# Eight-core transformer layer: the last four w2 blocks of the second column pair are multiplied from the tile in which they are made

### What is the reference?

```python
def absmean_quant(w):
    scale = jnp.mean(jnp.abs(w))
    mask = (jnp.abs(w) >= scale * 0.7).astype(w.dtype)
    return jnp.sign(w) * mask
...
h = jax.nn.gelu(jnp.einsum('bsd,fd->bsf', x, w1_q) + b1, approximate=False)
out = jnp.einsum('bsf,df->bsd', h, w2_q) + b2      # d = 2048, f = 8192
...
x = _layernorm(x + _L0_attn_ref(x, ...), axis=-1)
x = _layernorm(x + _L0_ffn_ref(x, ...), axis=-1)
```

### What does the change do?

For `k == 7` of the second pair the blocks are no longer stored to `w2p1` and loaded into `R3`: `b_raw(7, i, 1)` is now the place in `MC` where ScalarE has written them. Its three sums are stored and loaded as before. TensorE's wait at step 35 counts one load where it counted two, and also waits for ScalarE's last value of `k = 7`. In `load_next` the waits for the sums now come ahead of those for the blocks.

```diff
     def b_raw(k, i, pair=0):
         if pair == 1 and k == 0:
             return ma8[:, 2 * i * KB:2 * (i + 1) * KB]
+        if pair == 1 and k == 7:
+            return mc8[:, 2 * i * KB:2 * (i + 1) * KB]
...
         def load_next(k):
+            e.wait_ge(d_ds[0], 16 * (2 * k + 2))
+            e.wait_ge(d_ds[1], 16 * (k + 1))
+            if k == 7:
+                return
             for i in range(4):
                 e.wait_ge(cs_signal(k, i), n_cs(k))
-            e.wait_ge(d_ds[0], 16 * (2 * k + 2))
-            e.wait_ge(d_ds[1], 16 * (k + 1))
...
         def store_block(k, i, cv):
+            if k == 7:
+                return
             e.wait_ge(a_cv, n_cv(k, cv))
...
             if n == 8 and i == 0:
-                e.wait_ge(d_bn[s], 32)
+                e.wait_ge(d_bn[s], 32 if s < 3 else 16)
+                if s == 3:
+                    e.wait_ge(a_cv, n_cv(7, V3R))
```

### Where does the old version spend its time?

How to read it: one execution, slowest core, us unless ns; L and a number is a source line. 1 busy time by engine, 2 the same in 40 slices (tenths; PEclk the granted TensorE clock), 3 DMA queues, 4 the chain that set the end, 5 groups by cost and what they waited for, 6 DMA issues and landing times.

```text
span 2355.8 us, 32564 instructions; the slowest of 8 cores (2333.9 to 2355.8 us)
## 1 busy us (share of the span) xinstructions
PE 2296.3 (97%) x10852; PEld 1048.3 (45%) x10852; DVE 1401.3 (59%) x1733; ACT 1067.0 (45%) x1307; POOL 744.8 (32%) x538
## 2 busy tenths in 40 slices
PE   6999999999999999999999999999999999999998
PEld 2444444444444444444444444434444444444443
DVE  2322344444566667666778878679876653654454
ACT  0134677743333466666566666614775760000000
POOL 3000000003443444545677776505434430000000
PEclk9999999999999999999999999999999999999999
DMA  9997898797765899999677777696888989555443
GB/s 170 201 222 211 193 206 199 163 243 232 250 246 193 229 290 276 283 291 285 220 244 236 238 252 244 192 286 211 278 258 248 281 263 325 209 194 192 153 158 125
DMA packets 127555, 541.14 MB, mean 230 GB/s; under 512 B 13216, under 2 KB 45984, under 8 KB 85280
## 3 DMA queue, kind: packets, MB, share of 16 engines
q1 hardware_dynamic: 59760, 348.72, 49.2%
q0 software_dynamic: 26048, 124.27, 21.1%
q10 hardware_dynamic: 41584, 66.07, 7.7%
HBM read 477.67 MB, written 98.57 MB: 245 GB/s over the span
## 4 chain that ended last, share of the span: by engine, by line
PE 88%; DMA 5%; DVE 3%; issue 2%; ACT 1%; SPq 1%; POOL 0%; ACTq 0%; DVEq 0%; POOLq 0%
PE PB L1061 29%; PE PB L1192 25%; PE PB L988 9%; PE PB L1025 9%; PE PB L962 4%; PE PB L955 4%; PE PB L921 2%; DMA R<-w2p 2%; PE PB L1052 2%; DMA MB<-w2h 1%; PE PB L1161 1%; DMA MA<-w2h 1%; DMA R<-xb 1%; PE PB L1004 1%; PE PB L977 1%
## 5 line engine op out<-in xcount | busy, mean ns | idle before, releaser
L1061 PE MATMUL PB<-R,RW 128*128 128x512 bf16 x2400 | 537.6, 379 | 0.0
L1192 PE MATMUL PB<-R 128*128 128x512 fp8e4 x1760 | 411.8, 381 | 5.0 <-DMA R<-w2p 5.0
L1061 PEld LDWEIGHTS PB<-R,RW 128*128 128x128 fp8e4 x2400 | 235.0, 98 | 283.5 <-issue 1.0
L1192 PEld LDWEIGHTS PB<-R 128*128 128x128 bf16 x1760 | 172.9, 98 | 215.3 <-issue 10.0
L820 POOL TENSOR_TENSOR RW<-MC 128x1024 fp8e4<-128x1024 fp8e4 x120 | 257.0, 2174 | 10.1 <-DVE MC L1324 5.9
L1061 PE MATMUL PB<-R,MC 128*128 128x512 bf16 x960 | 230.0, 383 | 9.0 <-DVE RW L1430 9.0
L988 PE MATMUL PB<-R,MB 128*128 128x512 bf16 x1024 | 231.1, 379 | 0.0
L1192 PE MATMUL PB<-RW,R 128*128 128x512 fp8e4 x832 | 197.8, 379 | 0.6 <-DVE R L1501 0.6
L1453 DVE TENSOR_TENSOR R<-R 128x2048 bf16<-128x2048 bf16 x56 | 73.6, 1315 | 204.6 <-PE PB L1192 167.7
L1606 ACT ACTIVATE MB<-MB 128x1024 f32<-128x1024 f32 x108 | 113.5, 1054 | 125.9 <-DMA MB<-w2h 123.9
L988 PEld LDWEIGHTS PB<-R,MB 128*128 128x128 bf16 x1024 | 100.1, 98 | 120.7
(11 more groups left out here) (183 smaller groups left out, 3402.1 us busy)
## 6 DMA issues: line engine op xcount, KB each, us to landing
MA<-w1h SPq DMA_DIRECT2D x125, 1024.0 KB, 7.6
R<-hd SPq DMA_DIRECT2D x64, 1024.0 KB, 6.8
MB<-w2h SPq DMA_DIRECT2D x108, 512.0 KB, 7.9
MA<-w2h POOLq DMA_DIRECT2D x32, 1024.0 KB, 8.1
MB<-w2h SPq DMA_DIRECT2D x19, 1024.0 KB, 5.8
R<-xb POOLq DMA_DIRECT2D x32, 512.0 KB, 70.1
x1s<-R POOLq DMA_DIRECT2D x16, 1024.0 KB, 6.5
hd<-RW ACTq DMA_DIRECT2D x64, 256.0 KB, 6.0
```

The lines of the kernel that those rows point to most:

```text
L1061: ins = e.matmul(PB[m_bank(u, i)], w[:, dc * 128:(dc + 1) * 128], x[:, dc * 512:(dc + 1) * 512], start=(dc == 0), stop=(dc == 7))
L1192: ins = e.matmul(PB[z_bank(n, i)], a, w[:, j * 512:(j + 1) * 512], start=(s == 0 and kk + j == 0), stop=(s == 3 and kk + j == 4))
```

### How fast was the old version?

| | us |
|---|---|
| time, median of 3 runs | 2353.42 |
| the 3 runs | 2347.95 to 2389.35 |
| the profiled execution | 2357.33 |
| its slowest core's span (core 4) | 2355.8 |
| spans of the 8 cores | 2333.9 to 2355.8 |
| TensorE matmul busy, core 4 | 2296.3 (97%) |
| DMA, mean over the span | 230 GB/s |

### What did the forecast say?

TensorE was taken to bound the kernel nearly everywhere; 5.02 us of idle time and 1.43 us of slower matmuls, together 6.4 us, were to go, giving 2347 us, range 2339 to 2356 us.

### What happened to the run time?

The edit hardly moved the run time (-0.33%).

The changed kernel takes 0.9967 of the time of the kernel before (95% interval 0.9951 to 0.9983): 2343.33 and 2339.60 us against 2347.66 to 2353.42 us. The profiled execution took 2343.33 us, its spans 2325.7 to 2341.8 us.

What follows compares the result with a forecast made beforehand.

Steps and rivals of the forecast that it cites:

- 5.02 us of idle time ahead of step 35: Ahead of step 35 on core 4, TensorE's idle time waiting for the load of k = 7: all 5.02 us go.
- 1.43 us for 32 matmuls at a lower clock behind it: Behind that wait, 32 matmuls took 8.50 us against 7.07 us undisturbed; without the pause 1.43 us should go too.
- The only place where the moved blocks can be felt is the wait for the load: Just ahead of the last unbroken 350.40 us of matmuls, only step 35's wait for k = 7 feels the change.
- after that nothing downstream waits: After step 35's wait nothing later in the kernel waits, so what is won, together 6.4 us, stays.
- 1 MB less is about 2.7 us for each transfer: On full DMA engines at 384 GB/s, each transfer removed saves about 2.7 us; all queued behind comes up to 5 us earlier.
- The sums are needed 5 us earlier; at most a short wait.: Ahead of step 35's fourth product, sums of k = 6 and 7 are needed some 5 us earlier; at most a short wait.
- Reading in place brings no wait.: At step 35, ScalarE wrote the blocks at about 1944 us, over 40 us before use, so no wait.
- The other side: Pause moves to the load of k = 6 or the sums, adding about 6 us: 2360 us; over 2% slower had 0.02.

### Why was the prediction right, and what it saw too narrowly?

**The main cause.** The change saves 7.7 us of TensorE's time in the stage of steps 32 to 39, the first two passes of the second pair, mean of the eight cores (105.4 us before, 97.7 us after, 96.7 us without any pause), because it takes 2 MB off DMA engines that have no time left there (a share of 0.96 to 1.02 on core 4 before, from 1920 us until step 36), so that all loads behind come earlier. That TensorE doesn't wait for this one load isn't the cause: with the store and the load put back but used by nobody the stage took 104.7 us and the whole kernel 1.0012 (0.9995 to 1.0029) of the time before. The kernel before without the store and the load of *other* blocks, those of k = 6, and with TensorE's wait for the load of k = 7 kept, took 0.9970 (0.9950 to 0.9989), the same gain as the change's 0.9967. Each half counts: with the load alone put back the stage took 101.9 us, with the stores alone 101.3 us. One thing stays open for the load: SyncE issues in order, and the load of k = 7 also held it, for about 1.4 us on core 4; the runs don't separate that from the time of the DMA engines. The stores, which GpSimd issues, leave SyncE's program as it is.

**The size.** The prediction was 6.4 us less, 2347 us in all; the kernel became 0.33% faster, about 7.8 us, with 2343.33 and 2339.60 us. Its sum was taken from core 4: 5.02 us of idle time ahead of step 35, and 1.43 us for 32 matmuls at a lower clock behind it. Both terms came out on that core: step 34 with the pause fell from 17.27 to 12.09 us and step 35 from 13.52 to 12.09 us. Over all cores the same two terms are larger: TensorE's waits fell by 5.6 us in the mean (6.2 to 0.7 us), and the slower matmuls behind them by 2.1 us (2.4 to 0.3 us). Core 4's stage was the shortest of the eight (103.3 us; the others 103.4 to 107.5 us). Core 4 had the longest span for what happened ahead of step 32, not for what happened here.

**"The only place where the moved blocks can be felt is the wait for the load", "after that nothing downstream waits".** These are the steps that failed. They hold for core 4. On cores 1, 5 and 7 TensorE waited only 0.7 to 1.7 us for the load and then 4.0 to 5.7 us at step 36, where VectorE stood for the rows of z, in which it sums up the output and whose loads were queued behind those of w2. The change shortens that wait too, from 4.0 to 5.7 us down to none on cores 1 and 5 and 1.3 us on core 7. And something downstream does wait after the change: on cores 0 and 3, whose pauses ahead of step 35 are gone, the wait at step 36 grew from none to 1.1 and from 0.9 to 2.4 us. The sum came out near from a mechanism told too narrowly, which is luck in part: the wait that the chain shows is one of several at which the same queue is late.

**"1 MB less is about 2.7 us for each transfer", store and load alike.** Borne out as a price in waits: put back alone, the load raised TensorE's waits in the stage by 3.1 us and the stores raised them by 2.7 us, mean of the eight cores. As a price in time it is low, 4.2 and 3.7 us, since slower matmuls follow some of the pauses; each of these differences has an error of about 0.9 us, so load and stores can't be told apart. The rate was chosen with some luck: 384 GB/s is that of a window behind the wait, and at 280 GB/s, core 4's rate from 1955 to 1965 us before, 1.05 MB would take 3.7 us. With the stores alone put back, the last was issued 64 us before the end of the wait on core 7. The Trainium skill, "DMA: Bandwidth & Descriptors", section "Issuing engines are not separate DMA queues", says that DMAs started by the scalar, sync and gpsimd engines run on the same 16 DMA engines and interleave. The trace agrees: stores that GpSimd issues lengthened the stage by 3.7 us, through waits for loads that SyncE issues.

**"The sums are needed 5 us earlier; at most a short wait."** (The sums of blocks of k = 6 and 7, loaded behind the blocks and used in the fourth product of step 35.) Right: step 35 takes 12.08 to 12.13 us on all cores after the change. It was close: with the load put back and unused, the sums were what TensorE waited for on six of the eight cores (1.0 to 2.8 us).

**Reading in place brings no wait.** Right: step 35 reads from the tile `MC` at 1.03 us for four matmuls, as elsewhere.

**The other side**, a pause moved to the load of k = 6 or to the sums with the time at 2360 us, didn't come about with the change, since bytes were taken away. With both transfers put back unused, the pause did move to the sums on core 4 (4.9 us), and the gain was gone.

**Idle time and clock.** Of the 8.7 us above the undisturbed stage before, TensorE's waits are 6.2 us, mean of the eight cores; the rest, 2.4 us, is slower matmuls behind the pauses. On core 1 before, four matmuls took 1.86 us behind a pause of 5.56 us and 1.03 us ahead of it. The granted clock was at the lower of its two levels of 1.2 and 2.4 GHz, 0.50, from 1991 to 1997.7 us, and at the upper, 1.00, from 2000 us (the windows' length, busy time of PE, PEld, DVE, ACT, POOL, granted clock, DMA share, GB/s):

```profile
1991.00:1997.70 6.70, 5.43 (x13) 1.90 (x14) 6.70 (x12) 0.00 (x0) 0.00 (x0) 0.50 0.87 317
2000.00:2005.00 5.00, 5.00 (x25) 2.26 (x24) 4.72 (x8) 0.95 (x4) 0.00 (x0) 1.00 0.02 3
```

The Trainium skill, "TensorE: Matmul & The Clock Gate", section "Part 1: The HAM clock gate", states 1.2 GHz for an idle array and 2.4 GHz for a busy one. The trace agrees in the two levels.

### What carries over to other kernels?

Where DMA engines are full, the wait at which the matrix engine stops is only where the backlog is met; price a change there by the bytes that it takes out of the full stretch, stores as well as loads, add the slower matmuls behind the pauses, and look at several cores, since they can meet the backlog at different loads. To see whether a wait or its traffic costs the time, put the traffic back without the wait, and take other traffic of the same size out with the wait kept. For a gain smaller than the cores' differences, time the stage between two marked instructions on every core rather than the span.

### What did the runs show of the hardware?

Behind some pauses of TensorE the matmuls were slower, and the length of the pause alone doesn't tell which. On core 1 before, none were slower behind 1.71 us (32 matmuls in 7.07 us), and behind 5.56 us twelve took 1.86 to 1.91 us for four. On core 3 after, eight matmuls took 1.49 and 1.91 us for four behind 2.39 us; with what it cost in clock, this wait made step 36 4.2 us longer (16.32 for 12.09 us):

```profile
1987.27 1.49 PE L1200 MATMUL PB<-MA,R 128*128 128x512 fp8e4 x4 [2.39 <-DVE R L1525]
1988.54 1.91 PE L1200 MATMUL PB<-R 128*128 128x512 fp8e4 x4
```

But none were slower behind 2.50 us on core 0 before, nor behind 3.04 us on core 5 with the stores alone put back, one fence each:

```profile
1970.39 7.07 PE L1192 MATMUL PB<-R 128*128 128x512 fp8e4 x32 [2.50 <-DMA R<-w2p]
```

```profile
1982.39 1.02 PE L1200 MATMUL PB<-MA,R 128*128 128x512 fp8e4 x4 [3.04 <-DVE R L1525]
1983.25 1.03 PE L1200 MATMUL PB<-R 128*128 128x512 fp8e4 x4
```

In steps 32 to 39 of these profiles (of the last, cores 0 to 3) a stretch of slower matmuls followed none of the pauses of up to 1.9 us, some of those up to 3 us, and all 17 of 3.2 us and more.
